# Combined weight blocks made once and kept in DRAM, in a feed-forward, state-space, feed-forward kernel

### What is the reference?

```python
x = x + 0.5 * ffn(layernorm(x), w1, b1, w2, b2)
x = x + attn(layernorm(x), ...)     # rms norm, gate, conv, pointwise, two scans, out_w
x = x + 0.5 * ffn(layernorm(x), w1, b1, w2, b2)

def ffn(x, w1, b1, w2, b2):         # x 4 x 4096 x 1024, hidden 4096, fp32
    h = gelu(x @ w1 + b1)
    return h @ w2 + b2
```

### Which lines change?

GpSimd makes the sums only for the first group's 32 blocks. After each it stores the whole buffer, with A11, A12, S3 (in the place of A21), A22, S1, S2 and S4, 1.75 MB, to a new DRAM tensor. The first group's loads wait for the store of the buffer's last content. All later groups load the seven parts from there, and TensorE waits for no sums.

```diff
+    ap_wsc = dram("w_sc", [16, 2, 128, WS], "Internal")
...
+        w_out = [sem("w_out%d" % i) for i in range(4)]
...
                 for p in range(2):
                     n = 2 * (s % 2) + p
-                    e.dma_start(out=pv(O_W + n * WS, 2048), in_=src[c, 2 * (t % 2) + p]).then_inc(w_in[n], 16)
+                    if q == 0:
+                        if s >= 2:
+                            e.wait_ge(w_out[n], 16 * (s // 2))
+                        e.dma_start(out=pv(O_W + n * WS, 2048), in_=src[c, 2 * (t % 2) + p]).then_inc(w_in[n], 16)
+                    else:
+                        if s < 18:
+                            e.wait_ge(w_out[n], 16 * 8)
+                        e.dma_start(out=pv(O_W + n * WS, WS), in_=ap_wsc[t, p]).then_inc(w_in[n], 16)
...
         @block.gpsimd
-            for n in range(NQ * 32):
+            for n in range(32):
                 a = lambda which: pv(O_W + (n % 4) * WS + which, 512)
                 e.wait_ge(w_in[n % 4], 16 * (n // 4 + 1))
                 e.tensor_tensor(out=a(S1), in0=a(A21), in1=a(A22), op=ALU.add)
...
                 e.tensor_tensor(out=a(S4), in0=a(A12), in1=a(S2), op=ALU.subtract).then_inc(combined, 1)
+                e.wait_ge(combined, n + 1)
+                e.dma_start(out=ap_wsc[n // 2, n % 2], in_=pv(O_W + (n % 4) * WS, WS)).then_inc(w_out[n % 4], 16)
...
@@ tensor
-                                e.wait_ge(combined, 2 * s + 2)
+                                e.wait_ge(combined, min(2 * s, 30) + 2)
```

### What did one profiled run look like?

How to read it: one execution, slowest core, us unless ns; L and a number is a source line. 1 busy time by engine, 2 the same in 40 slices (tenths; PEclk the granted TensorE clock), 3 DMA queues, 4 the chain that set the end, 5 groups by cost and what they waited for, 6 DMA issues and landing times.

```text
span 3974.3 us, 44957 instructions; the slowest of 8 cores (3962.7 to 3974.3 us)
## 1 busy us (share of the span) xinstructions
PE 3827.2 (96%) x16704; PEld 3162.0 (80%) x16704; DVE 1523.8 (38%) x1854; ACT 529.9 (13%) x893; POOL 1366.3 (34%) x1029
## 2 busy tenths in 40 slices
PE   6799989999999999999999999999999999999999
PEld 4588878888888888888885688877778777778888
DVE  3523465424453344532442322442234422452222
ACT  1101111021110212100110110110011200111001
POOL 1344343334332343434400144433334433344443
PEclk9899999999999999999999999999999999999999
DMA  4222212322123221222263122223222421212221
GB/s 152 94 85 85 80 70 81 110 99 106 70 96 117 97 85 70 96 91 85 106 178 105 53 85 91 95 99 129 80 89 87 143 80 75 85 64 106 86 93 76
DMA packets 81844, 374.97 MB, mean 94 GB/s; under 512 B 7648, under 2 KB 13920, under 8 KB 48864
## 3 DMA queue, kind: packets, MB, share of 16 engines
q1 hardware_dynamic: 71488, 352.63, 24.9%
q10 hardware_dynamic: 10144, 19.48, 1.5%
HBM read 344.82 MB, written 27.26 MB: 94 GB/s over the span
## 4 chain that ended last, share of the span: by engine, by line
PE 85%; DVE 8%; DVEq 2%; ACT 1%; DMA 1%; issue 1%; ACTq 0%; SPq 0%
PE ps L473 70%; DVE pool L744 6%; PE ps L435 5%; PE ps L455 5%; DVEq L743 2%; PE ps L426 2%; ACT pool L580 1%; PE ps L522 1%; DVE pool L752 1%; PE ps L447 1%; DMA pool<-wz_r 1%; DMA pool<-pw_w 0%; PE ps L513 0%; DVE pool L748 0%; PE ps L417 0%
## 5 line engine op out<-in xcount | busy, mean ns | idle before, releaser
L473 PE MATMUL ps<-pool 128*128 128x256 f32 (+2 forms) x14336 | 3193.3, 384 | 97.0 <-DVE pool L744 95.3
L473 PEld LDWEIGHTS ps<-pool 128*128 128x128 f32 x14336 | 2720.3, 190 | 571.1 <-issue 132.3
L744 DVE TENSOR_TENSOR pool<-ps,pool 128x512 f32<-128x512 f32 (+2 forms) x924 | 655.6, 710 | 2181.1 <-PE ps L473 2011.4
L395 POOL TENSOR_TENSOR pool<-pool 128x512 f32<-128x512 f32 x256 | 344.8, 1347 | 2494.1 <-DMA pool<-w2s 1316.9
L744 DVE TENSOR_TENSOR pool<-pool 128x528 f32<-128x528 f32 (+2 forms) x692 | 669.1, 967 | 107.7 <-ACT pool L580 47.9
L397 POOL TENSOR_TENSOR pool<-pool 128x512 f32<-128x512 f32 x256 | 342.3, 1337 | 37.0 <-issue 0.9
L400 POOL TENSOR_TENSOR pool<-pool 128x512 f32<-128x512 f32 x256 | 341.9, 1336 | 37.0 <-issue 0.9
L398 POOL TENSOR_TENSOR pool<-pool 128x512 f32<-128x512 f32 x256 | 352.6, 1377 | 0.0
L580 ACT ACTIVATE pool<-pool,smalls_s 128x256 f32<-128x256 f32 (+5 forms) x448 | 243.2, 543 | 314.5 <-DVE pool L744 287.6
L435 PE MATMUL ps<-pool 128*128 128x264 f32 (+2 forms) x1024 | 228.2, 382 | 8.6 <-DMA pool<-wz_r 8.6
L435 PEld LDWEIGHTS ps<-pool 128*128 128x128 f32 x1024 | 195.9, 192 | 37.8 <-issue 9.6
(11 more groups left out here) (35 smaller groups left out, 303.4 us busy)
## 6 DMA issues: line engine op xcount, KB each, us to landing
pool<-w1s SPq DMA_DIRECT2D x128, 1024.0 KB, 7.0
pool<-w2s SPq DMA_DIRECT2D x128, 1024.0 KB, 7.0
pool<-wz_r SPq DMA_DIRECT2D x32, 512.0 KB, 4.8
pool<-ow_r SPq DMA_DIRECT2D x32, 512.0 KB, 3.9
pool<-gate_sc ACTq DMA_DIRECT2D x16, 512.0 KB, 5.8
pool<-x_sc SPq DMA_DIRECT2D x4, 2048.0 KB, 11.0
out_fm<-pool SPq DMA_DIRECT2D x32, 256.0 KB, 9.0
pool<-T_fm SPq DMA_DIRECT2D x3, 2112.0 KB, 9.7
```

The lines of the kernel that those rows point to most:

```text
L395: e.tensor_tensor(out=a(S1), in0=a(A21), in1=a(A22), op=ALU.add)
L473: mm = e.matmul(PS[:, BANK[p] + i, :n], pv(O_W + (2 * (s % 2) + i) * WS + which + k * 128, 128), moving(off_b, off_t, operand, k, n), star ...
L744: return e.tensor_tensor(out=out, in0=a, in1=b, op=op)
```

### How fast was the old version?

| | before |
|---|---|
| time, median of 3 runs | 3998.47 us (3975.77 to 4616.06) |
| the profiled execution's own time | 3975.85 us |
| its span | 3974.3 us (cores 3962.7 to 3974.3) |
| mean granted TensorE clock | 0.987 to 0.989 |
| TensorE busy | 3827.2 us, 96% |
| VectorE busy | 1523.8 us, 38% |
| GpSimd busy | 1366.3 us, 34% |
| HBM read, written | 344.82 MB, 27.26 MB |

### What happened to the run time?

Run time went down by 1.3%.

| | before | after |
|---|---|---|
| time, median of 6 runs each | 4019.89 us | 4029.88 us |
| lowest of them | 3975.77 us | 3934.2 us |
| ratio after / before | | 0.9869, interval 0.9832 to 0.9905 |
| TensorE clock in the profile, cores 4 to 7 | 0.988 to 0.989 | 0.992 to 0.996 |
| spans of cores 4 to 7 in the profile | 3962.7 to 3972.3 us | 3893.3 to 3909.7 us |

The kernel became 1.3% faster. In half of the executions, the profiled one after the change among them, the cores of one die ran at a lower granted clock, so the ratio leaves those executions out, and readings of the profiles are taken from core 5, on the other die (3966.8 us before, 3909.7 after).

A forecast was written before the change was run, and what follows sets the result against it. The prediction took TensorE's fp32 matmuls to bound the kernel. From 3975 us it took 40 us for shorter waits for VectorE and added 5 us for the gate weights: 3940 us, range 3900 to 3985.

The forecast's parts named there:

- TensorE bounds the kernel, and its short waits for VectorE (36 of 1.9 us) are what can be won: In the groups: TensorE's fp32 matmuls fill 3827 of 3974 us; 36 waits for VectorE hold 67.7 us.
- The sums are not on the path themselves: Per pair of blocks: landing takes 7 us and eight sums 10.8 us, while a slot occupies TensorE for about 25.7 us.
- Each of 31 waits shrinks by 1.3 us, 40 us: TensorE's waits for VectorE in the groups: an estimated 1.3 us less for each of 31, 40 us.
- 0.26 us per operation: VectorE's operations with both inputs in SBUF: mean time saved without GpSimd's sums, from 967 and 709 ns.
- a combination of four: Four VectorE operations on the path that make combined tiles: 4 x 0.26 = 1 us shorter on average without the sums.
- The waits lie where a quarter of the hidden layer goes from up to down: Place claimed for TensorE's waits for VectorE, 36 of 1.9 us each: there VectorE makes the combined tiles.
- The first group's stores have 20 us of room: First group, where the sums are made and stored: the stores were given 20 us of room and no cost.
- Gate weights wait 5 us longer, by the larger loads: Between the passes: gate weights queue behind a larger pair's load, so the wait of 8.6 us grows by about 5.
- The strongest rival, 4090 us by transfers that don't fit a slot: Later groups' loads stretch beyond 25.7 us; TensorE waits some 1 us for each of 112 pairs; slower by over 2%: 0.06.
- the estimated 12: A later pair's load: 3.67 MB in place of 2.1 MB, landing in about 12 us instead of 7, still inside 25.7.

### Why was the prediction right?

**The outcome and its cause.** The change made the kernel 1.3% faster (ratio 0.9869, interval 0.9832 to 0.9905; 3934.2 us at the lowest, where 3940 was forecast). The main cause is that in seven of the eight groups GpSimd no longer reads SBUF while VectorE works with two SBUF inputs. Those operations fell from 967 to 732 ns, and TensorE's waits for VectorE from 94.9 to 40.1 us on one core. It is shown by runs: additions by GpSimd on a spare tile that nothing waits for brought some 50 us back, differences with the old operands brought the whole of the ns and of the waits back (966 ns, 98.2 us), and fills, which keep GpSimd just as busy but read nothing, brought nothing (727 ns, 41.0 us).

**TensorE bounds the kernel, and its short waits for VectorE (36 of 1.9 us) are what can be won: right.** On core 5 the waits for VectorE fell from 34 to 14.

**The sums are not on the path themselves: right.** Before, TensorE had no wait for GpSimd, and GpSimd's differences on the old operands, whose results nobody used, brought all of its waits for VectorE back.

**Each of 31 waits shrinks by 1.3 us, 40 us: the mechanism was right, the size was low, at 54.8 us.** Over the 33 short waits of core 5 that is 1.7 us each. The 0.26 us per operation were a mean over operations that met a sum and others that did not. Where the sums meet a row of them, eight operations lose 3.7 us, and it is this row that counts, not a combination of four: four of the eight are layer norm work of the next group. Of the 54.8 us 10.1 fell in the first group (12.4 to 2.3 us), where GpSimd still makes every sum, only later and further apart; what did it there no run shows.

**The waits lie where a quarter of the hidden layer goes from up to down: this reading of the trace was wrong.** Only 11 of the 33 lie in a slot that begins such a quarter's down part, and that transition comes 32 times. All but two lie in slots 10 to 15 of groups 0 and 4 to 6 (19) and in slots 0 to 7 of groups 1 to 3 (12), where VectorE also has layer norm work. Such work alone doesn't make a wait: groups 1 and 2 have it in slots 10 to 15 as well, most of these longer on TensorE by a gate block (32 for 25 us), and have none there. Additions put in the second half of the groups of the second pass and the first half of those of the first alone cost as much as additions everywhere (waits of 72.3 and 73.9 us), and additions in the other halves cost nothing (40.5 us).

**Left out: the clock, 17 us.** The same matmuls took 3190.6 us before and 3173.2 after on core 5, whose granted clock rose from 0.988 to 0.993. A stretch behind a wait had 0.91 or 0.94, unbroken ones 1.00. So the waits cost more than their own length, here 17.4 us beside 54.8.

**"The first group's stores have 20 us of room": this step failed, for 8.2 us.** The first group has five new waits for GpSimd. After each store that GpSimd issues, it stands idle for 4.9 us on average before the second of its next sums, 151 us in all. The sums and stores of one pair took 24 us there (480.57 to 504.63 us), where its sums took 12 before, and a slot has 26 on TensorE, so a pair's sums end too late now and then. As the first group's waits for VectorE fell by 10.1 us, the group as a whole lost nothing.

**Gate weights wait 5 us longer, by the larger loads: not shown.** They waited 3 us longer on core 5 (8.8 us), but 9.6 us with the old small loads and the sums left out.

**The strongest rival, 4090 us by transfers that don't fit a slot: it didn't come.** A load landed in 11.1 us, near the estimated 12. With sums and traffic both left out the cores at a clock of at least 0.985 took 3899.3 us in the median, 70 us less than the kernel before and 5 us less than a kernel with all the traffic and fills in place of the sums. So 235 MB more cost about 5 us, where the later groups' sums cost about 70.

In sum, the mechanism was right, and the near hit of the number is in part luck. On core 5 the gain was put at 40 us and was 72 (54.8 + 17.4), the cost was put at 5 us and was 8 to 15, so 35 us were forecast and 57 came. The kernel's time is that of its slowest core, and in the three executions that the ratio uses that core had a clock of 0.985 or 0.986 and took 3933 to 3937 us, while cores 4 to 7 took 3893 to 3911 us at 0.993 to 0.996. That made up for most of the gain that was missed.

### What carries over to other kernels?

An engine that nobody waits for can still be the one to take work from, if it reads the same memory as an engine that is waited for: compare the same operation's mean where the suspect stands still and where it runs (here 709 and 967 ns). Then look for the places where the slowed engine is the last to be ready, since GpSimd's additions in one half of the slots cost all (72.3 us of waits) and in the other half nothing (40.5 us). With slots of 24 us and loads of 11 us, memory traffic was the cheaper way to have the sums again: some 5 us, where making them anew cost about 70.

### What did the runs show that was not expected?

A store issued by GpSimd holds up GpSimd. Waits on core 5 after the change, in the first group (us in total, times, longest):

```profile
POOL pool L406 <- issue: 150.8, 31, 6.9
```

and one such place in the timeline:

```profile
480.57 1.26 POOL L404 TENSOR_TENSOR pool<-pool 128x512 f32<-128x512 f32 x1 [0.80 <-DMA pool<-w2s]
...
492.53 0.57 POOL L411 DMA_DIRECT2D w_sc<-pool  x1 [0.55 <-POOL pool L409]
493.12 1.28 POOL L404 TENSOR_TENSOR pool<-pool 128x512 f32<-128x512 f32 x1
499.61 1.26 POOL L406 TENSOR_TENSOR pool<-pool 128x512 f32<-128x512 f32 x1 [5.20 <-issue]
...
504.06 0.57 POOL L411 DMA_DIRECT2D w_sc<-pool  x1 [0.55 <-POOL pool L409]
```

The issue is shown with 0.57 us, the next sum starts at once, but the one behind the following drain comes 5.2 us late. In the kernel before, and with the stores left out, that gap is missing. The stores went through a queue that the kernel before doesn't use (packets, MB, share of 16 engines):

```profile
q0 software_dynamic: 4608, 58.72, 3.6%
```

What GpSimd does in the gap, and whether stores issued by another engine would avoid it, no run here tells.

The time of a GpSimd operation went with its operands: an addition took 1096 ns where both inputs and the output are one tile, a difference 1335 ns with different inputs and a third tile as output. Both are means over operations of which some met VectorE's.
